# A graph kernel's build stage: one of five one-hots moved to ScalarE, the count check folded into the eviction, eight one-hot buffers

## The edit

- VectorE writes four tiles per job, no longer five: ScalarE makes the one-hot scaled by the third weight part, with an activation (`Copy`, scale per partition) of the unscaled lane one-hot. TensorE does the matmul of that part last in the job, and waits for ScalarE's semaphore `s_third` before it.
- ScalarE does the thirds of all jobs up to six past the end of a window before it evicts that window.
- The check of the counts by `look_over` is gone. The eviction of the counts' bank is now a `Relu` activation with `accum_out`, which leaves the sum of each row; at the end VectorE asks whether any such sum is over 256.
- There are eight one-hot buffers, no longer four. They lie in the tiles `B` and `Fb[1]`, no longer in `slots`; the scratch that `look_over` wrote there is gone.

```diff
@@ -40,7 +40,7 @@
 HB, LB = 25, 32
 FINE = 16
 SLOTS = 3
-NB = 4
+NB = 8
 PART = 256
 CODE_BITS = 13
 
...
@@ -293,10 +291,9 @@
         at = 0
         stageW = [carve(TILES * UNIT, of=slots).rearrange("p (t n) -> p t n", n=UNIT) for _ in range(2)]
         stageC = [carve(TILES * UNIT // 2, BF16, slots).rearrange("p (t n) -> p t n", n=UNIT) for _ in range(2)]
-        OH_S = [carve(4 * P // 2, BF16, slots).rearrange("p (k n) -> p k n", k=4) for _ in range(NB)]
-        OH_D = [carve(WCOLS // 2, BF16, slots) for _ in range(NB)]
+        sums = carve(WINDOWS, of=slots)
         fetched = [carve(2 * P, I32, slots).rearrange("p (e k) -> p e k", k=2) for _ in range(2)]
-        cols = [carve(5 * P, of=slots).rearrange("p (k n) -> p k n", k=5) for _ in range(2)]
+        cols = [carve(6 * P, of=slots).rearrange("p (k n) -> p k n", k=6) for _ in range(2)]
         ints = [carve(P, I32, slots) for _ in range(4)]
         keyed = [carve(2 * P, of=slots).rearrange("p (k n) -> p k n", k=2) for _ in range(2)]
         wpart = carve(P // 2, BF16, slots)
...
@@ -305,6 +302,11 @@
         rows_f = carve(BATCHES * 8, of=slots).rearrange("p (b s) -> p b s", s=8)
         first_of = carve(BATCHES, of=slots)
         assert at <= CHUNKS * CH * HALF, at
+        in_B = B[:, :, :].rearrange("p t d -> p (t d)").bitcast(BF16)
+        in_F = Fb[1][:, :, :].rearrange("p t d -> p (t d)").bitcast(BF16)
+        OH_S = [in_B[:, n * 4 * P:(n + 1) * 4 * P].rearrange("p (k n) -> p k n", k=4) for n in range(NB)]
+        OH_D = [in_F[:, n * WCOLS:(n + 1) * WCOLS] for n in range(NB)]
+        THIRD, FIRST, SECOND, ONE = range(4)
         stab3 = TMP[:, :, :].rearrange("p t d -> p (t d)").bitcast(BF16).rearrange("p (t n g) -> p t n g", t=TILES, n=3)
 
 
...
@@ -896,16 +897,12 @@
                     act.wait_ge(s_onehot, P * (b - 1))
                 act.copy(cols[b % 2][:, 0:3, :], bank[6 + b % 2][:, 0:3 * P].rearrange("p (k n) -> p k n", k=3)).then_inc(s_cols, 1)
 
-            def look_over(g):
-
-
-                act.wait_ge(s_evict, WPU * (g + 1))
-                if g:
-                    act.wait_ge(s_over, g)
-                for k, t in enumerate((slice(0, TILES // 2), slice(TILES // 2, TILES))):
-                    to = (B, Fb[1])[k][:, :, :].rearrange("p t d -> p (t d)").bitcast(BF16)[:, 0:(t.stop - t.start) * UNIT].rearrange("p (t n) -> p t n", n=UNIT)
-                    ins = act.activation(to, stageC[g % 2][:, t, :], ACT.Relu, bias=limit[:, :], accum_out=over[:, 2 * g + k:2 * g + k + 1])
-                ins.then_inc(s_over, 1)
+            def third_part(j):
+
+
+                u, c, b = j % NB, slice(j % P, j % P + 1), j // P % 2
+                act.wait_ge(s_onehot, j + 1)
+                act.activation(OH_S[u][:, THIRD, :], OH_S[u][:, ONE, :], ACT.Copy, scale=cols[b][:, 2 + THIRD, c]).then_inc(s_third, 1)
 
             def evict(w):
 
...
@@ -913,25 +910,24 @@
                 g, wi = divmod(w, WPU)
                 if wi == 0 and g >= 2:
                     act.wait_ge(s_store[g % 2], 32 * (g // 2))
-                    act.wait_ge(s_over, g - 1)
-                if wi == 2 and g >= 1:
-                    look_over(g - 1)
                 act.wait_ge(s_jobs, FIRST_JOB[w + 1])
                 two = [ps[:, (2 * (w % SLOTS) + k) * 512:(2 * (w % SLOTS) + k) * 512 + WCOLS].rearrange("p (t n) -> p t n", n=WIN) for k in range(2)]
-                act.copy(stageC[g % 2][:, :, wi * WIN:(wi + 1) * WIN], two[1])
+                act.activation(stageC[g % 2][:, :, wi * WIN:(wi + 1) * WIN], two[1], ACT.Relu, accum_out=sums[:, w:w + 1])
                 act.copy(stageW[g % 2][:, :, wi * WIN:(wi + 1) * WIN], two[0]).then_inc(s_evict, 1)
 
             take_columns(0)
-            taken_batches, pieces = 1, 0
+            taken_batches, pieces, thirds = 1, 0, 0
             for w in range(WINDOWS):
                 while taken_batches < BATCHES and FIRST_JOB[w] > P * (taken_batches - 1) + 20:
                     take_columns(taken_batches)
                     taken_batches += 1
+                while thirds < min(N_JOBS, FIRST_JOB[w + 1] + NB - 2):
+                    third_part(thirds)
+                    thirds += 1
                 evict(w)
                 if w >= 8 and w % 20 == 0 and pieces < SCRATCH_DMAS:
                     scratch_piece(pieces)
                     pieces += 1
-            look_over(MU - 1)
             assert taken_batches == BATCHES and pieces == SCRATCH_DMAS, (taken_batches, pieces)
 
             def root():
...
@@ -1065,9 +1061,11 @@
                 pe.wait_ge(s_onehot, j + 1)
                 oW, oC = (bank[2 * (w % SLOTS) + m][:, 0:WCOLS] for m in range(2))
                 edge = dict(start=k == 0, stop=k == CAP[w] - 1)
-                nc.tensor.matmul(oC, OH_S[u][:, 0, :], OH_D[u], **edge)
-                for m in range(3):
-                    ins = nc.tensor.matmul(oW, OH_S[u][:, 1 + m, :], OH_D[u], start=k == 0 and m == 0, stop=k == CAP[w] - 1 and m == 2)
+                nc.tensor.matmul(oC, OH_S[u][:, ONE, :], OH_D[u], **edge)
+                for n, m in enumerate((FIRST, SECOND, THIRD)):
+                    if m == THIRD:
+                        pe.wait_ge(s_third, j + 1)
+                    ins = nc.tensor.matmul(oW, OH_S[u][:, m, :], OH_D[u], start=k == 0 and n == 0, stop=k == CAP[w] - 1 and n == 2)
                 ins.then_inc(s_jobs, 1)
 
 
...
@@ -1385,11 +1383,13 @@
                 if j >= NB:
                     v.wait_ge(s_jobs, j - NB + 1)
                 v.tensor_scalar(OH_D[u], iota_w, cols[b][:, 0, c], None, ALU.is_equal)
-                v.tensor_scalar(OH_S[u][:, 0, :], iota_b, cols[b][:, 1, c], None, ALU.is_equal)
-                for m in range(3):
-                    ins = v.tensor_scalar(OH_S[u][:, 1 + m, :], iota_b, cols[b][:, 1, c], cols[b][:, 2 + m, c], ALU.is_equal, ALU.mult)
+                v.tensor_scalar(OH_S[u][:, ONE, :], iota_b, cols[b][:, 1, c], None, ALU.is_equal)
+                for m in (FIRST, SECOND):
+                    ins = v.tensor_scalar(OH_S[u][:, m, :], iota_b, cols[b][:, 1, c], cols[b][:, 2 + m, c], ALU.is_equal, ALU.mult)
                 ins.then_inc(s_onehot, 1)
 
+            for c in cols:
+                v.memset(c[:, 2 + ONE, :], 1.0)
             key_rows(0)
             weight_parts(0)
             for j in range(N_JOBS):
...
@@ -1413,10 +1413,9 @@
             v.tensor_copy(stab3[:, :, 2, :], stab).then_inc(s_stab, 1)
 
 
-            v.wait_ge(s_over, MU)
             v.wait_ge(s_evict, WINDOWS)
-            st.done(v.tensor_reduce(bad[:, 1:2], over[:, :], AX, ALU.max))
-            st.done(v.tensor_scalar(bad[:, 1:2], bad[:, 1:2], 0.0, None, ALU.is_gt))
+            st.done(v.tensor_reduce(bad[:, 1:2], sums, AX, ALU.max))
+            st.done(v.tensor_scalar(bad[:, 1:2], bad[:, 1:2], MAX_COUNT, None, ALU.is_gt))
             st.done(v.tensor_tensor(bad[:, 0:1], bad[:, 0:1], bad[:, 1:2], ALU.max))
             v.tensor_copy(cols[0][:, 0, 0:D], bad[:, 0:1].to_broadcast([P, D])).then_inc(s_large, 1)
             v.wait_ge(s_largeT, 1)
```

More of the change, by code:

```diff
@@ L203, in gnn_kernel @@
         JS = [sb(f"JS{u}", [P, GRP], I32) for u in range(RING)]
-        over = sb("over", [P, 2 * MU])
-        limit = sb("limit", [P, 1])
         bad = sb("bad", [P, 2])
@@ L400, in gnn_kernel @@
         s_store = [sem(f"s_store{u}") for u in range(2)]
-        s_over = sem("s_over")
+        s_third = sem("s_third")
         s_slow_dve = sem("s_slow_dve")
@@ L757, in _ @@
             st.done(g.memset(ones_s, 1.0))
-            st.done(g.memset(limit[:, :], 1.0 - MAX_COUNT))
             st.done(g.tensor_copy(ident_bf[:, :], ident[:, :]))
```

## The computation

```python
# layer 0 (twice), layer 1 (5 steps, with loops and degree weights), layer 2 (10 steps)
agg = jax.ops.segment_sum(x[src], dst, num_segments=n)
m   = jax.ops.segment_sum(w[:, None] * h[row], col, num_segments=n)
agg = jax.ops.segment_sum(f[src] * edge_weight[:, None], dst, num_segments=n)
# layer 3: gated messages, summed by source; a layernorm follows each layer
agg = jax.ops.segment_sum(gate * h[dst] * (cw * mj)[:, None], src, num_segments=N)
```

## Where the time went without the edit

| | before |
|---|---|
| time, median of 3 runs | 11201.05 us (11200.25 to 11210.21) |
| the profiled execution: its own time / its span | 11202.72 / 11200.9 us |
| busy over the span: PE / DVE / ACT | 8675.0 / 5129.7 / 1832.3 us |
| 1000 to 2500 us (build), busy: PE / DVE / ACT | 1160.16 / 1496.25 / 599.08 us |
| 2500 to 3000 us (the build's end, then the next stage), busy: PE / DVE / ACT | 343.94 / 470.53 / 260.83 us |
| granted TensorE clock from 1000 to 2500 us, of full speed | 0.98 |
| jobs in the build (128x392 one-hots written by L1387) | 2458 |
| scaled one-hots, 128x128 (L1390) | 7374, busy 1952.6 us, mean 347 ns |
| evictions by ACT (L921 and L922) | 784 each, mean 488 and 495 ns |
| the count check by ACT (L907) | 56 passes of 128x2688 and 56 of 128x2800, 2547 and 2625 ns |

### Profiler output for the unedited kernel

The page is one execution under the profiler, slowest core; times in us unless marked ns, Lnnn a source line. Parts: engine busy times, 40 slices in busy tenths (PEclk is TensorE's granted clock), DMA queues, the critical chain, the costliest instruction groups (busy, mean ns, idle before and its releaser), DMA issues.

```text
span 11200.9 us, 159673 instructions
## 1 busy us (share of the span) xinstructions
PE 8675.0 (77%) x51313; PEld 4312.1 (38%) x51313; DVE 5129.7 (46%) x17441; ACT 1832.3 (16%) x2970; POOL 3427.2 (31%) x3526
## 2 busy tenths in 40 slices
PE   5777777777688999799999999999888745555553
PEld 5222222222354555433333333333333244444443
DVE  4999999999755444300000000000000145555555
ACT  0012333455300000011111011010000011111111
POOL 1111111100000000054545454543000077777774
PEclk6999999999789999899999999999999955555555
DMA  1022322344478999899999999999999933333334
GB/s 25 18 87 121 137 107 111 131 169 164 142 267 310 365 365 356 289 390 385 392 385 391 389 388 389 388 389 397 410 410 410 345 64 62 63 63 62 63 62 42
DMA packets 1500023, 2660.88 MB, mean 238 GB/s; under 512 B 567637, under 2 KB 949749, under 8 KB 1478583
## 3 DMA queue, kind: packets, MB, share of 16 engines
q1 hardware_dynamic: 1380535, 2467.16, 60.1%
q0 software_dynamic: 111680, 114.40, 5.2%
q10 hardware_dynamic: 7536, 76.01, 1.7%
HBM read 2330.11 MB, written 359.04 MB: 240 GB/s over the span
## 4 chain that ended last, share of the span: by engine, by line
SPq 35%; DVE 26%; PE 16%; POOL 14%; issue 7%; DMA 1%; POOLq 0%; ACT 0%; DVEq 0%; ACTq 0%
SPq L627 27%; DVE slots L1390 15%; POOL slots L763 14%; PE ps L1159 13%; SPq L616 7%; DVE slots L1387 5%; DVE slots L1388 4%; PE ps L1035 1%; PE ps L1169 1%; DMA slots<-W_d 0%; PE ps L1109 0%; DVE ST L1638 0%; DMA slots<-hv_d,JS 0%; SPq L533 0%; PE ps L1104 0%
## 5 line engine op out<-in xcount | busy, mean ns | idle before, releaser
L1159 PE MATMUL ps<-slots,F 128*49 128x448 f32 x13720 | 3197.2, 561 | 321.0 <-DMA slots<-W_d 320.3
L817 POOL DMA_INDIRECT coef_d<-work,IS x1568 | 1518.2, 968 | 3721.6 <-DVE work L1629 3269.2
L763 POOL DMA_INDIRECT slots<-hv_d,JS x1664 | 1623.5, 976 | 1710.9 <-DVE JS L1751 1204.5
L1390 DVE TENSOR_SCALAR slots<-side,slots 128x128 bf16<-128x128 bf16 x7374 | 1952.6, 347 | 0.0
L1159 PEld LDWEIGHTS ps<-slots,F 128*49 128x49 f32 x13720 | 1007.8, 127 | 2237.8 <-issue 2208.6
L1070 PE MATMUL ps<-slots 128*128 128x392 bf16 x7374 | 1653.5, 334 | 0.0
L1159 PE MATMUL ps<-slots 128*49 128x448 bf16 x14406 | 1389.0, 354 | 62.6 <-DVEq L1743 41.5
L1245 PE MATMUL ps<-slots 128*128 128x49 f32 x3328 | 757.5, 415 | 778.2 <-DVE slots L1775 778.2
L1068 PE MATMUL ps<-slots 128*128 128x392 bf16 x2458 | 836.2, 340 | 618.9 <-DVE slots L1390 571.9
L1638 DVE COPY ST<-ps 49x448 f32<-49x448 f32 x238 | 149.3, 627 | 2422.7 <-PE ps L1159 2415.5
L1245 PEld LDWEIGHTS ps<-slots 128*128 128x128 f32 x3328 | 724.9, 330 | 821.6 <-issue 821.6
(11 more groups left out here) (275 smaller groups left out, 6058.5 us busy)
## 6 DMA issues: line engine op xcount, KB each, us to landing
slots<-W_d SPq DMA_DIRECT2D x980, 1568.0 KB, 19.0
slots<-Cb_d SPq DMA_DIRECT2D x686, 784.0 KB, 6.6
W_d<-slots SPq DMA_DIRECT2D x56, 2744.0 KB, 8.0
Cb_d<-slots SPq DMA_DIRECT2D x56, 1372.0 KB, 12.3
coef_d<-TMP ACTq DMA_DIRECT2D x8, 5355.0 KB, 16.4
slots<-coef_d SPq DMA_DIRECT2D x208, 204.0 KB, 2.6
work<-ea_d SPq DMA_DIRECT2D x196, 160.0 KB, 15.5
ea_d<-in_edge_attr ACTq DMA_DIRECT2D x25, 1250.0 KB, 6.0
```

Source lines behind the costliest of these rows:

```text
L763: return g.indirect_dma_start(out=to, out_offset=None, in_=table, in_offset=bass.IndirectOffsetOnAxis(ap=index, axis=0))
L817: g.indirect_dma_start(out=coef_d[:, :], out_offset=bass.IndirectOffsetOnAxis(ap=IS[q][:, c:c + 1], axis=0), in_=CO[:, q, c, :], in_offset ...
L1159: ins = nc.tensor.matmul(part[h][o:o + D1, 0:HALF].rearrange("p (u n) -> p u n", u=UPH), FP[parity][:, m % 3, t, 0:D1] if bf16 else Fb[par ...
L1390: ins = v.tensor_scalar(OH_S[u][:, 1 + m, :], iota_b, cols[b][:, 1, c], cols[b][:, 2 + m, c], ALU.is_equal, ALU.mult)
```

## Expected

VectorE was taken to bound the build where the change acts. From 11201 us, 548 us for one scaled one-hot per job and 5 us at the tail gave 10648, with a small loss 10660 us; range 10630 to 10750 us.

## Measured

Faster: a run takes 4.8% less time than it did.

| | before | after |
|---|---|---|
| time, median | 11201.68 us (11200.25 to 11210.21, 4 runs) | 10664.03 us (10659.6 to 10665.48, 4 runs) |
| ratio to before, 95% interval | | 0.9518 (0.9501 to 0.9534) |
| span of the profiled execution | 11200.9 us | 10662.8 us |
| first 128x392 one-hot to VectorE's first op behind the last one-hot | 261.9 to 2945.47 us: 2683.6 | 261.8 to 2399.97 us: 2138.2 |
| from there to VectorE's first op of the next stage (the memset of `RT`) | to 2981.55 us: 36.1 | to 2439.71 us: 39.7 |

The kernel is 4.8% faster. The build's job loop is 545.4 us shorter; its tail and the rest are 3.7 us longer each, and 545.4 - 3.7 - 3.7 = 538.0, the difference of the spans to 0.1 us.

What follows compares the result with a forecast made beforehand.

Steps and rivals of the forecast that it cites:

- VectorE writes one 128x128 one-hot less per job: Build's job loop: VectorE's 1.06 us per job becomes about 0.84, over 2,458 jobs 548 us less.
- TensorE can follow: Job loop: TensorE's four matmuls at 0.165 us each take 0.66 us per job, below VectorE's 0.84.
- ScalarE is close, but below: Windows of two jobs: a third takes 0.2 to 0.3 us, a window 1.3 to 1.6 us, against VectorE's 1.68.
- The rival that windows of two jobs become bound by ScalarE: At 0.35 us per third or 0.1 us more handoffs, 362 windows give back 20 to 60 us; no chance stated.
- The small loss at windows of two jobs: Job loop, windows of two jobs: a small loss there raises the sum from 10648 to 10660 us.
- The tail: Behind the last eviction: the check of the counts (2.55 and 2.62 us) goes, saving some 5 us.
- While ScalarE evicts, TensorE waits for the next third for about a microsecond; eight buffers let VectorE run on through that: Job loop at evictions: TensorE waits about a microsecond for a third; eight one-hot buffers keep VectorE running.
- The strongest way to a slower kernel: VectorE, ScalarE, TensorE fall into step at every window: 784 x 1 us against 553 saved, about 11430 us; slower 0.03.

Runs made afterwards that it cites:

- all four kernels: Kernels with ScalarE making the third scaled one-hot: old check 10950.7 us (four buffers), 10846.4 (eight); new check 10660.2 (four), 10664.0 (eight).

## Afterwards

### Why the prediction was right, and where its steps missed

The forecast was 10660 us with a range from 10630 to 10750, faster with 0.96; the kernel took 10664 us, from 11202.

**The main cause: VectorE writes one 128x128 one-hot less per job.** VectorE bounded the build: in the kernel before one job took it 1.06 us, three scaled one-hots 0.67 us of that. The prediction took 0.223 us off 2,458 jobs, 548 us. Measured: the distance between the starts of two jobs fell to 0.84 us, and the loop over all jobs from 2683.6 to 2138.2 us, by 545.4 us or 0.222 us per job. With that one-hot given back to VectorE and all else of the change kept, the kernel took 11201.4 us against 11202.0 before, ratio 1.0 (0.999 to 1.0009). So the buffers and the new check gain nothing by themselves; the gain is this product of jobs and distance, which the new check, as said below, let through whole. VectorE was as good as never idle in the loop, before (2677.09 of 2683.5 us busy) and after (2131.59 of 2138 us). It was right to price the one-hot by distances of starts: the listed mean of one such one-hot, 347 ns, times 2,458 would have given 853 us.

**TensorE can follow: right.** Its four matmuls at 0.165 us each need 0.66 us per job, below 0.84. It was busy for 1893 of 2138 us at a granted clock of 0.99, the upper level.

**ScalarE is close, but below: right.** The estimate was 0.2 to 0.3 us for a third and 1.3 to 1.6 us for a window of two jobs. Behind a long instruction, where ScalarE worked without a pause, a third came every 0.30 us and such a window every 1.34 us, 1.43 with the row's sum, against VectorE's 1.68. The rival that windows of two jobs become bound by ScalarE was set at a third of 0.35 us, or 0.1 us more of handoffs; for the first, the prediction's own terms make 0.38 + 0.38 + 0.2 + 0.7 = 1.66 us at most, still below 1.68. The Trainium skill, in "ScalarE: Activation LUTs", section "What ACT_TABLE_LOAD costs", gives an activation with a pointer operand about 280 ns and 0.833 ns per element, and an overlap of 93 ns back to back. By that, an estimate, a 128-element third lasts 387 ns and one comes every 0.29 us; the trace agrees, with a mean of 404 ns and 0.30 us between two.

**The small loss at windows of two jobs: not there.** The prediction put 12 us on it (10648 became 10660 us). VectorE idles for 6.4 us in the 2138 us of the loop, which is no more than in the kernel before (2683.5 us with 2677.09 busy).

**The tail: wrong in sign, by a small amount.** The prediction took 5 us off for the last check of the counts, which stood behind the last eviction. In the kernel before that check ended at 2952.8 us while VectorE was at other work (the split of a table) up to 2954.66, so it lay off the path:

```profile
2952.61 0.19 ACT L907 ACTIVATION_READ_ACCUMULATOR F<-slots,limit 128x1 f32 x1
```

```profile
2952.96 1.78 DVE L1413 CAST TMP<-work 128x1568 bf16<-128x1568 f32 x1
2954.66 0.26 DVE L1418 TENSOR_REDUCE bad<-over 128x1 f32<-128x112 f32 x1
```

In a kernel without that check, but with the third scaled one-hot back on VectorE, the tail (from the last one-hot to the next stage) was 2980.60 - 2943.90 = 36.7 us, where it had been 36.1. In the changed kernel it got longer, to 39.7 us. ScalarE now does the thirds of up to six more jobs before it evicts a window, so the last unit's store is issued 2405.12 - 2399.97 = 5.15 us behind the last one-hot and not 2947.55 - 2945.47 = 2.08 us, and the table's store behind it takes longer to land. The issues after and before, by the DMA view (KB each, us to landing):

```profile
stab_d<-TMP SPq DMA_DIRECT2D x1, 1176.0 KB, 30.3
```

```profile
stab_d<-TMP SPq DMA_DIRECT2D x1, 1176.0 KB, 26.5
```

The next stage waits for the table's store. That the table's store is slowed by the late unit's store is argued from this order. With four buffers, where ScalarE runs two jobs ahead, the unit's store is issued 2404.01 - 2400.56 = 3.45 us behind the last one-hot and the tail is 2437.57 - 2400.56 = 37.0 us, which fits. The 3.7 us that the rest of the kernel is longer stay unexplained; the times of one kernel spread by as much.

**"While ScalarE evicts, TensorE waits for the next third for about a microsecond; eight buffers let VectorE run on through that": wrong as a cause.** With four buffers the changed kernel took 10660.2 us, ratio to before 0.9516 (0.95 to 0.9532), the same as with eight, and VectorE waited for TensorE 0.2 us in the whole loop. The distances say why: ScalarE's two evictions of a window hold a third back by 0.83 us, a job is then done some 2 us behind its one-hots at worst (an estimate), and four buffers give 3 x 0.84 = 2.5 us of room. What eight buffers did was something else. As ScalarE then makes the thirds of six more jobs before it evicts, TensorE's matmuls waited for a free pair of PSUM banks 173.6 us in 584 places, and for a third only 4.2 us; with four buffers they did not wait for banks at all, for thirds 10.6 us. The weight loads ahead of them waited for a third 0.8 us at most with eight buffers, 1.0 us with four. VectorE bounds the loop either way, so it cost nothing there.

**What the prediction left out: the new check of the counts makes the room.** It was priced as a few microseconds at the end. In the kernel before the old check cost nothing: it held ScalarE for 5.3 us per unit of 14 windows, TensorE needed ScalarE only to free banks (it waited 12.0 us for that in the whole loop), and VectorE did not wait. Once TensorE takes an operand from ScalarE for every job, and VectorE's pace is 0.84 us, the same 5 us are on the path. With the old check put back into the changed kernel it took 10846.4 us, 182 us more; with ScalarE's third as the only change to the kernel before (old check, four buffers) 10950.7 us, 251 us gained and not 538. What TensorE waited for differs. In the first, with eight buffers, one check made TensorE wait 5.85 us for the eviction behind it and VectorE 3.8 us, and in all TensorE waited 312.8 us for evictions and 63.2 us for thirds. In the second it waited 282.6 us for thirds and 1.0 us for evictions. How much of the loss is the operand, and how much the faster pace over the same three pairs of banks, no run separates. The strongest way to a slower kernel by the prediction, that the three engines fall into step at every window (11430 us), thus had its seed here, though at a check and not at every window: VectorE waited for TensorE 260 us in all in the kernel with the third alone. But even that kernel was 2.2% faster than before, and with the new check VectorE's idle time was 6.4 us.

### What to carry to other kernels

Price an instruction taken off the bounding engine by the distance between starts, times its count, and then ask of the engine that takes it over for its longest block, not only for its mean load: here the load left room in all four kernels, and a block of 5 us that had been free cost 182 to 291 us. Here it paid to fold a rare long instruction into the short ones when its engine became a supplier for every step. To cut it into four passes that still follow each other without a pause left 182 us of loss; passes spread between the windows were not tried.

One-hot buffers alone do not cover such a block. Eight of them were 5.9 us of room against a check of 5.7 us, and VectorE still waited 3.8 us, as the three pairs of banks were full first. With no such block, more buffers bought nothing. Count the room in every resource between the two engines, and look at the order of work on the engine that fills one and frees the other.

The folded check is another test than the old one: it asks for the sum of 392 counts and not for a single one, so an input with small counts can send the kernel to its slower paths. On this input it does not: the kernel behind the build took 8223.1 us after and 8219.4 us before.

### What the runs showed of the hardware

TensorE's clock made the stall longer in the changed kernel with the old check put back. At one check TensorE waited 5.85 us, up to 2230.21 us. The granted clock was 0.80 from 2223 to 2229 us, 0.55 from 2229 to 2234 us, and 1.00 from 2234 to 2240 us: mostly the lower level of 1.2 GHz behind the wait, then 2.4. A job (four matmuls) begun at 2230.21 was followed by the next at 2231.49, 1.28 us later; at the upper level the distance is 0.66 us. By an estimate from these distances, about 1 of the 3.8 us that VectorE waited there comes from that: 0.6 us for the first job that it waited for, and the second wait of 0.38 us. The windows view of that kernel:

```profile
2223.00:2229.00 6.00, 1.36 (x8) 0.59 (x6) 5.32 (x26) 5.78 (x9) 0.00 (x0) 0.80 0.97 417
2229.00:2234.00 5.00, 3.79 (x14) 1.84 (x15) 1.86 (x8) 5.00 (x16) 0.00 (x0) 0.55 0.52 217
2234.00:2240.00 6.00, 6.00 (x38) 3.55 (x37) 6.00 (x29) 5.56 (x17) 0.00 (x0) 1.00 0.01 4
```

The Trainium skill, in "TensorE: Matmul & The Clock Gate", section "Part 1: The HAM clock gate (the "warmup" mystery)", says that the default state is throttled, to half the clock, and that activity releases it; the last two rows agree (0.55, then 1.00).

A row sum taken with an eviction is nearly free: it adds 0.09 us to the 0.74 us between the start of a window's first copy and the next instruction behind its second, where the pass of its own took 5.3 us for 14 windows, 0.38 us each.
